# Explicit first and last step lists for each engine around a two-layer graph-attention kernel

**Trace summary.** The page is one execution under the profiler, slowest core; times in us unless marked ns, Lnnn a source line. Parts: engine busy times, 40 slices in busy tenths (PEclk is TensorE's granted clock), DMA queues, the critical chain, the costliest instruction groups (busy, mean ns, idle before and its releaser), DMA issues.

```text
span 1329.5 us, 33333 instructions
## 1 busy us (share of the span) xinstructions
PE 1270.0 (96%) x10511; PEld 923.1 (69%) x10511; DVE 1208.7 (91%) x4399; ACT 1251.7 (94%) x3699; POOL 909.0 (68%) x1104
## 2 busy tenths in 40 slices
PE   5789999999999999999999999999999999999974
PEld 3557777777777777777777777777777767777642
DVE  4679999999999999999999999999999999999885
ACT  4569999999999999999999999999999999999975
POOL 2376677777667677766767776776777677677651
PEclk9899999999999999999999999999999999999986
DMA  5000000000000000000000000000000000000000
GB/s 159 13 15 3 27 25 16 27 27 28 15 27 25 16 27 27 27 16 27 18 24 27 28 17 26 25 16 27 27 28 16 27 25 16 27 27 16 14 13 24
DMA packets 29837, 33.74 MB, mean 25 GB/s; under 512 B 10464, under 2 KB 29664, under 8 KB 29664
## 3 DMA queue, kind: packets, MB, share of 16 engines
q1 hardware_dynamic: 29664, 31.62, 7.6%
HBM read 19.03 MB, written 12.58 MB: 24 GB/s over the span
## 4 chain that ended last, share of the span: by engine, by line
PE 89%; DVE 2%; issue 1%; ACT 1%; POOL 1%; POOLq 0%; DVEq 0%; ACTq 0%
PE job L487 27%; PE pt L570 19%; PE job L499 14%; PE unit L540 7%; PE job L637 7%; PE job L591 6%; PE job L475 4%; PE unit L561 3%; PE job L646 2%; PE job L483 1%; DVE unit L1016 1%; PE job L626 1%; DVE y L1022 0%; ACT p L761 0%; ACT pT L769 0%
## 5 line engine op out<-in xcount | busy, mean ns | idle before, releaser
L761 ACT ACTIVATE p<-y,min 128x256 f32<-128x256 f32 x768 | 394.8, 540 | 2.4 <-DVE min L1022 2.4
L1016 DVE SCALAR_TENSOR_TENSOR unit<-unit,s,dst 128x256 f32<-128x256 f32 x768 | 335.8, 482 | 12.6 <-DVE min L1022 0.5
L570 PE MATMUL pt<-ident,p 128*128 128x128 f32 x2304 | 333.6, 277 | 10.8 <-ACT pT L769 4.2
L487 PE MATMUL job<-w,h 128*128 128x384 f16 x1728 | 314.3, 328 | 6.3 <-DVE h L904 4.4
L570 PEld LDWEIGHTS pt<-ident,p 128*128 128x128 f32 x2304 | 271.1, 143 | 40.3 <-issue 12.2
L1022 DVE CUSTOM_DVE_ANT_0 y<-unit,mask 128x256 f32<-128x256 f32 x768 | 290.4, 414 | 0.0
L1147 POOL TENSOR_SCALAR p<-p,rec 128x256 f32<-128x256 f32 x384 | 177.0, 477 | 120.3 <-DVE rec L952 120.0
L487 PEld LDWEIGHTS job<-w,h 128*128 128x128 f16 x1728 | 169.8, 98 | 102.4 <-issue 7.4
L769 ACT ACTIVATE pT<-pt 128x512 f32<-128x512 f32 x384 | 232.5, 624 | 2.2 <-PE pt L570 2.2
L499 PE MATMUL job<-h,w 128*128 128x256 f16 x1728 | 216.3, 274 | 3.2 <-DVE h L904 3.2
L714 ACT ACTIVATE p<-y,min 128x256 f32<-128x256 f32 x384 | 190.6, 499 | 9.5 <-PE pt L570 8.8
(11 more groups left out here) (115 smaller groups left out, 2289.6 us busy)
## 6 DMA issues: line engine op xcount, KB each, us to landing
xb<-in_x_dram SPq DMA_DIRECT2D x32, 384.0 KB, 3.2
out_dram<-y SPq DMA_DIRECT2D x32, 384.0 KB, 2.5
pT<-in_w_all_dram SPq DMA_DIRECT2D x4, 576.0 KB, 7.4
adj_raw<-in_adj_dram SPq DMA_DIRECT2D x32, 64.0 KB, 1.9
prod<-in_w_all_dram SPq DMA_DIRECT2D x1, 576.0 KB, 5.5
p<-in_w_all_dram SPq DMA_DIRECT2D x1, 576.0 KB, 6.3
out_row<-in_bf_dram SPq DMA_DIRECT2D x1, 192.0 KB, 6.3
src_row<-in_w_src_dram SPq DMA_DIRECT2D x1, 192.0 KB, 6.5
```

The source lines that it names most:

```text
L487: last = mm(bank[:, 0:H], rows[:, i, c, t * P:(t + 1) * P], w16[:, w, j, c, :], start=n == 0, stop=(c, i, j) == (NC - 1, *TERMS[-1]))
L570: last = nc.tensor.transpose(pt_ps[u % 2][:, (2 * hh + kt) * P:(2 * hh + kt + 1) * P], probs[:, u % 3, hh, kt * P:(kt + 1) * P], ident[:])
L761: last = op(p1[:, u % 3, hh, :], y1[:, u % YB, hh, :], ACT.Exp, bias=min1[:, u, hh:hh + 1], scale=-1.0, accum_out=sum1[:, t, h:h + 1])
L1016: V.scalar_tensor_tensor(leaky[:, hh * T:(hh + 1) * T], bank[:, hh * T:(hh + 1) * T], s8[par][:, t, h:h + 1], dst5[:, c % 2, hh, :], ALU.a ...
```

**Starting point.**

| | before |
|---|---|
| median of three runs | 1330.54 us (1330.3 to 1330.57) |
| the profiled execution: its time / its span | 1331.37 us / 1329.5 us |
| PE busy | 1270.0 us, 96% |
| ACT busy | 1251.7 us, 94% |
| DVE busy | 1208.7 us, 91% |
| POOL busy | 909.0 us, 68% |
| mean granted clock of TensorE | 0.984 |
| bytes read / written in HBM | 19.03 MB / 12.58 MB |

**Task.**

```python
# x (32, 256, 384) f32, adj (32, 256, 256) bool; every batch is independent
h = jnp.maximum(_layernorm(x), 0.0)
# layer 0: 6 heads of 64
q, k, v = heads(h @ Wq + bq), heads(h @ Wk + bk), heads(h @ Wv + bv)
probs = softmax(q @ k.T / sqrt(64) + where(adj, 0.0, -9e15))
x = x + (probs @ v) @ Wf + bf
h = jnp.maximum(_layernorm(x), 0.0)
# layer 1: 12 heads of 32
hh = einsum("bnd,ade->bane", h, W)
attn = leaky(tanh(hh) @ w_src + (tanh(hh) @ w_dst).T)        # slope 0.2
attn = softmax(where(adj, attn, -999.0))
out = elu(attn @ hh + b)
gate = sigmoid(h @ H_w.T + H_b)
return x + gate * out + (1.0 - gate) * h
```

**Patch.**

`STARTING` and `ENDING` give each engine a list of single steps (step, index, batch; in `ENDING` the batch is counted back from the last one). `sequence` joins them: the starting list, then the unchanged table for the rounds 3 to NB-3, then the ending list. `walk` and `Count` both read `sequence`. The pieces of the weights' preparation become steps of their own in the starting list (`SUM_W`, `HIGH_W`, `LOW_W`, `LARGEST`, `SCALES`, `GATE_BIAS`, `BIAS_V`, `LOAD_W` and others). They get semaphores of their own in place of counts of one shared chain. `make_pick` on POOL moves ahead of the walk, and `GATES` waits for the `SKIP` of the batch before. The diff, cut; `...` stands for what is left out:

```diff
+STARTING = {
+    "PE": steps("""
+        SUMS_T 0 0, SPREAD 0 0, BIAS_V 0 0, LN_T0 0 0, SUMS_T 1 0, LN_T0 1 0, SPREAD 1 0, Q 0 0, K 0 0,
+        SUMS_T 2 0, Q 1 0, QK 0 0, Q 2 0, K 1 0, SPREAD 2 0, K 2 0, QK 1 0, V 0 0, V 1 0, LN_T0 0 1, PT0 0 0,
+        PT0 1 0, LN_T0 1 1, QK 2 0, Q 0 1, Q 1 1, PT0 2 0, K 0 1, PT0 3 0, K 1 1, PT0 4 0, PT0 5 0, PV0 0 0,
+        PV0 1 0, QK 0 1, OUT0 0 0, OUT0 1 0, QK 1 1, Q 2 1, K 2 1, V 0 1, LN_T1 0 0, LN_T1 1 0, QK 2 1, PT0 0 1,
+        HEADS 0 0, HEADS 1 0, V 1 1, PT0 1 1, LN_T0 0 2, PT0 2 1, GATE 0 0, LN_T0 1 2, GATE 1 0, Q 0 2, PT0 3 1,
...
+    """),
...
+ENDING = {
+    "PE": steps("""
+        QK 0 0, GATE 1 1, PT1 9 2, QK 1 0, PT1 10 2, PT1 11 2, QK 2 0, PT0 0 0, PV1 0 2, DST_T 0 1, PT0 1 0,
+        DST 0 1, PV1 1 2, PT0 2 0, PT0 3 0, DST 1 1, PV0 0 0, PT0 4 0, PT0 5 0, OUT_T 0 2, OUT_T 1 2, PT1 0 1,
+        PV0 1 0, DST 2 1, DST 3 1, PT1 1 1, OUT0 0 0, OUT0 1 0, PT1 2 1, PT1 3 1, DST 4 1, LN_T1 0 0, PT1 4 1,
+        LN_T1 1 0, HEADS 0 0, HEADS 1 0, DST 5 1, GATE 0 0, PT1 5 1, PT1 6 1, GATE 1 0, PT1 7 1, PT1 8 1,
+        PV1 0 1, PT1 9 1, DST_T 0 0, PT1 10 1, DST 0 0, DST 1 0, PT1 11 1, PT1 0 0, DST 2 0, PV1 1 1, PT1 1 0,
...
+FIRST, LAST = 3, 2
+
+def sequence(engine, n_batch):
+
+    order = list(STARTING[engine])
+    for n in range(FIRST, n_batch - LAST):
+        order += [(step, idx, n - LAG[phase]) for phase, step, idx in ORDERS[engine]]
+    return order + [(step, idx, n_batch - 1 - back) for step, idx, back in ENDING[engine]]
...
-        def walk(eng, order, parts, after={}):
-
-
-            for n in range(-2, NB + 3):
-                for phase, step, idx in order:
-                    b = Batch(n - LAG[phase])
-                    if step in parts and 0 <= b.ref < NB:
-                        parts[step](b, b.ref % 2, idx)
-                if n in after:
-                    after[n]()
+        def walk(engine, parts):
+
+            for step, idx, ref in sequence(engine, NB):
+                b = Batch(ref)
+                parts[step](b, b.ref % 2, idx)
...
-                    if b.ref == 0 and (step, p) == ("Q", 0):
-                        sums_transposed(1)
-                    if b.ref == 0 and (step, p) == ("K", 0):
-                        largest_spread(1)
...
-                if b.ref == 0 and k == 1:
-                    sum_weight(WF)
-                    sum_weight(WV)
...
-                if b.ref == 0 and i == 0:
-                    low_weight(WH)
-                    low_weight(WG)
...
+                if b.ref >= 1:
+                    pool.wait_ge(s_skip, n_skip.after(b.back(1), "SKIP"))
                 G.tensor_scalar(gate[par][:], gtanh[:], 0.5, 0.5, ALU.mult, ALU.add)
```

More of the change, by code:

```diff
@@ L67, in steps @@
 def steps(text):
-    return [(phase, step, int(idx)) for phase, step, idx in (entry.split() for entry in text.split(","))]
+    entries = [entry.split() for entry in text.split(",")]
+    return [tuple(int(part) if part.isdigit() else part for part in entry) for entry in entries]
+STARTING = {
[5 more added lines that the diff above has]
+        HEADS 0 0, HEADS 1 0, V 1 1, PT0 1 1, LN_T0 0 2, PT0 2 1, GATE 0 0, LN_T0 1 2, GATE 1 0, Q 0 2, PT0 3 1,
+        Q 1 2, DST_T 0 0, PT0 4 1, DST 0 0, K 0 2, PT0 5 1, PV0 0 1, DST 1 0, PV0 1 1, K 1 2, PT1 0 0, PT1 1 0,
+        DST 2 0, OUT0 0 1, OUT0 1 1, V 0 2, PT1 2 0, K 2 2, DST 3 0, PT1 3 0, PT1 4 0, V 1 2, LN_T1 0 1,
+        LN_T1 1 1, DST 4 0, PT1 5 0, PT1 6 0, DST 5 0, HEADS 0 1, HEADS 1 1, PT1 7 0, Q 2 2, GATE 0 1, PT1 8 0,
+        PT1 9 0, QK 0 2, GATE 1 1, PT1 10 0, PT1 11 0, QK 1 2, PV1 0 0, DST_T 0 1, PT0 0 2, QK 2 2, DST 0 1,
+        PT0 1 2, PV1 1 0, PT0 2 2, LN_T0 0 3, PT0 3 2, LN_T0 1 3, PT0 4 2, DST 1 1, PV0 0 2, Q 0 3, K 0 3,
+        PT0 5 2, DST 2 1, Q 1 3, DST 3 1, PT1 0 1, PV0 1 2, OUT_T 0 0, PT1 1 1, OUT_T 1 0, OUT0 0 2, PT1 2 1,
+        OUT0 1 2, V 0 3, PT1 3 1, DST 4 1, PT1 4 1, K 1 3, K 2 3, PT1 5 1, V 1 3, DST 5 1, LN_T1 0 2, LN_T1 1 2,
+        PT1 6 1, Q 2 3, PT1 7 1, HEADS 0 2, HEADS 1 2, GATE 0 2, PT1 8 1, QK 0 3, LN_T0 0 4, PT1 9 1, PT1 10 1,
+        QK 1 3, GATE 1 2, PT1 11 1, QK 2 3, PV1 0 1, LN_T0 1 4, PT0 0 3, DST_T 0 2, PV1 1 1, DST 0 2, PT0 1 3,
+        PT0 2 3, Q 0 4, OUT_T 0 1, PT0 3 3, K 0 4, OUT_T 1 1, DST 1 2, DST 2 2, PT0 4 3, PV0 0 3, PT0 5 3,
+        PT1 0 2, V 0 4, PV0 1 3, K 1 4, DST 3 2, PT1 1 2, OUT0 0 3, PT1 2 2, OUT0 1 3, PT1 3 2, Q 1 4, PT1 4 2,
+        DST 4 2, Q 2 4, V 1 4, PT1 5 2, LN_T1 0 3, PT1 6 2, LN_T1 1 3, K 2 4, DST 5 2, HEADS 0 3, HEADS 1 3,
+        PT1 7 2, GATE 0 3, PT1 8 2
+    """),
+    "ACT": steps("""
+        SUM_W 0 0, SUM_W 1 0, HIGH_W 0 0, SUM_W 2 0, SUM_W 3 0, HIGH_W 1 0, LN_T0 0 0, LN_T0 1 0, SUM_W 4 0,
+        SUM_W 5 0, Q 0 0, HIGH_W 2 0, Q 1 0, HIGH_W 3 0, EXP0 0 0, EXP0 1 0, Q 2 0, V 0 0, EXP0 2 0, LN_T0 0 1,
+        V 1 0, LN_T0 1 1, EXP0 3 0, PT0 0 0, EXP0 4 0, Q 0 1, PT0 1 0, EXP0 5 0, PT0 2 0, PT0 3 0, Q 1 1,
+        HIGH_W 4 0, PT0 4 0, PT0 5 0, PV0 0 0, PV0 1 0, EXP0 0 1, HIGH_W 5 0, EXP0 1 1, Q 2 1, EXP0 2 1,
+        LN_T1 0 0, LN_T1 1 0, V 0 1, HEADS 0 0, HEADS 1 0, PT0 0 1, V 1 1, LN_T0 0 2, EXP0 3 1, EXP0 4 1,
+        GATE 0 0, LN_T0 1 2, EXP0 5 1, PT0 1 1, PT0 2 1, GATE 1 0, PT0 3 1, Q 0 2, SCALED 0 0, Q 1 2, PT0 4 1,
+        PT0 5 1, EXP1 0 0, PV0 0 1, SCALED 1 0, EXP1 1 0, PV0 1 1, SCALED 2 0, EXP1 2 0, EXP1 3 0, PT1 0 0,
+        PT1 1 0, EXP1 4 0, PT1 2 0, V 0 2, SCALED 3 0, PT1 3 0, PT1 4 0, EXP1 5 0, V 1 2, EXP1 6 0, LN_T1 0 1,
+        LN_T1 1 1, SCALED 4 0, PT1 5 0, SCALED 5 0, EXP1 7 0, EXP1 8 0, HEADS 0 1, HEADS 1 1, PT1 6 0, PT1 7 0,
+        EXP1 9 0, EXP1 10 0, PT1 8 0, Q 2 2, EXP1 11 0, PT1 9 0, EXP0 0 2, PT1 10 0, GATE 0 1, GATE 1 1,
+        EXP0 1 2, EXP0 2 2, PT1 11 0, PT0 0 2, EXP0 3 2, SCALED 0 1, EXP0 4 2, PT0 1 2, PT0 2 2, LN_T0 0 3,
+        PT0 3 2, LN_T0 1 3, SCALED 1 1, EXP0 5 2, EXP1 0 1, PV0 0 2, PT0 4 2, Q 0 3, EXP1 1 1, SCALED 2 1,
+        PT0 5 2, Q 1 3, EXP1 2 1, PV0 1 2, PT1 0 1, SCALED 3 1, EXP1 3 1, PT1 1 1, EXP1 4 1, PT1 2 1, EXP1 5 1,
+        ELU_RELU 0 0, PT1 3 1, V 0 3, ELU_EXP 0 0, SCALED 4 1, EXP1 6 1, EXP1 7 1, PT1 4 1, PT1 5 1, V 1 3,
+        LN_T1 0 2, LN_T1 1 2, SCALED 5 1, EXP1 8 1, PT1 6 1, Q 2 3, PT1 7 1, EXP1 9 1, HEADS 0 2, HEADS 1 2,
+        EXP1 10 1, PT1 8 1, EXP1 11 1, LN_T0 0 4, PT1 9 1, PT1 10 1, GATE 0 2, EXP0 0 3, EXP0 1 3, EXP0 2 3,
+        GATE 1 2, PT1 11 1, LN_T0 1 4, PT0 0 3, EXP0 3 3, SCALED 0 2, PT0 1 3, PT0 2 3, EXP0 4 3, Q 0 4,
+        EXP0 5 3, PT0 3 3, SCALED 1 2, PT0 4 3, SCALED 2 2, EXP1 0 2, PV0 0 3, PT0 5 3, EXP1 1 2, EXP1 2 2,
+        V 0 4, PV0 1 3, PT1 0 2, EXP1 3 2, SCALED 3 2, PT1 1 2, ELU_RELU 0 1, EXP1 4 2, PT1 2 2, EXP1 5 2,
+        ELU_EXP 0 1, Q 1 4, PT1 3 2, EXP1 6 2, PT1 4 2, Q 2 4, SCALED 4 2, V 1 4, LN_T1 0 3, LN_T1 1 3, PT1 5 2,
+        PT1 6 2, EXP1 7 2, SCALED 5 2, EXP1 8 2, HEADS 0 3, PT1 7 2, EXP1 9 2, HEADS 1 3
+    """),
+    "DVE": steps("""
+        STATS0 0 0, COLUMNS 0 0, LARGEST 0 0, SCALES 0 0, LOW_W 0 0, LARGEST 1 0, LN_T0 0 0, LN_T0 1 0,
+        LOW_W 1 0, STATS0 0 1, SCALES 1 0, BIAS_ROW 0 0, K 0 0, LOW_W 2 0, SCORES0 0 0, LARGEST 2 0,
+        SCORES0 1 0, K 1 0, LOW_W 3 0, NORMP0 0 0, K 2 0, SCORES0 2 0, NORMP0 1 0, SCALES 2 0, GATE_BIAS 0 0,
+        NORMP0 2 0, SCORES0 3 0, LN_T0 0 1, LN_T0 1 1, SCORES0 4 0, SCORES0 5 0, NORMP0 3 0, NORMP0 4 0,
+        NORMP0 5 0, K 0 1, STATS0 0 2, GATE_BIAS 1 0, SCORE_ROWS 0 0, K 1 1, PV0 0 0, PV0 1 0, SCORES0 0 1,
+        OUT0 0 0, STATS1 0 0, OUT0 1 0, NORMP0 0 1, STATS1 1 0, AGGREGATE1 0 0, SCORES0 1 1, SCORES0 2 1,
+        LOW_W 4 0, K 2 1, NORMP0 1 1, LN_T1 0 0, LN_T1 1 0, SCORES0 3 1, SCORES0 4 1, NORMP0 2 1, LOW_W 5 0,
+        SKIP_H 0 0, GATE_BIAS 2 0, LN_T0 0 2, SCORES0 5 1, STATS0 0 3, NORMP0 3 1, NORMP0 4 1, LN_T0 1 2,
+        SCORE_SUM 0 0, DST_T 0 0, NORMP0 5 1, SCORES1 0 0, K 0 2, SCORES1 1 0, PV0 0 1, SCORES1 2 0, PV0 1 1,
+        SCORES1 3 0, K 1 2, SCORES1 4 0, OUT0 0 1, OUT0 1 1, STATS1 0 1, STATS1 1 1, AGGREGATE1 0 1,
+        SCORES1 5 0, SCORES1 6 0, K 2 2, SCORES1 7 0, LN_T1 0 1, LN_T1 1 1, SCORES1 8 0, SCORES1 9 0,
+        SCORES1 10 0, SCORES1 11 0, SCORES0 0 2, SCORES0 1 2, RECIP1 0 0, SCORE_SUM 0 1, SCORES0 2 2,
+        NORMP0 0 2, SCORES0 3 2, NORMP0 1 2, STATS0 0 4, DST_T 0 1, PV1 0 0, NORMP0 2 2, SCORES0 4 2,
+        NORMP0 3 2, SCORES0 5 2, PV1 1 0, NORMP0 4 2, SCORES1 0 1, LN_T0 0 3, LN_T0 1 3, SCORES1 1 1,
+        NORMP0 5 2, SCORES1 2 1, PV0 0 2, SCORES1 3 1, K 0 3, SCORES1 4 1, PV0 1 2, OUT_T 0 0, SCORES1 5 1,
+        OUT_T 1 0, SKIP_H 0 1, OUT0 0 2, SCORES1 6 1, OUT0 1 2, STATS1 0 2, STATS1 1 2, AGGREGATE1 0 2,
+        SCORES1 7 1, K 1 3, K 2 3, SCORES1 8 1, FINISH 0 0, LN_T1 0 2, LN_T1 1 2, SCORES1 9 1, SCORES1 10 1,
+        FINISH 1 0, SCORES1 11 1, SCORES0 0 3, LN_T0 0 4, SCORES0 1 3, RECIP1 0 1, SCORES0 2 3, SCORE_SUM 0 2,
+        NORMP0 0 3, SCORES0 3 3, SCORES0 4 3, NORMP0 1 3, NORMP0 2 3, PV1 0 1, SCORES0 5 3, DST_T 0 2,
```

(164 more changed lines are left out.)

50 lines of the change are left out of this document (12 added, 38 removed).

**Outcome.** The edit saved 1.3% of the run time.

The changed kernel takes 1313.96 us (median of 4 runs, 1311.49 to 1315.13) against 1330.42 us in the runs of the kernel before beside it: a ratio of 0.9874, 95% interval 0.9857 to 0.9891, or 16.5 us less. The profiled execution took 1314.09 us with a span of 1312.0 us. The engines do the same work: DVE is busy for 1208.4 us against 1208.7 before, ACT for 1251.8 against 1251.7, PE for 1268.4 against 1270.0, so nearly all of the difference is time in which they waited.

A forecast was written before the change was run, and what follows sets the result against it. In the steady rounds TensorE was taken as busy without a gap, ScalarE for 19.31 of 20 us. Head and tail gains gave 1330.5 - 10 - 6 = 1314.5 us, rounded to 1314; range 1304 to 1323 us.

The forecast's parts named there:

- The steady rounds: Between head and tail: their table is unchanged, so their pace was expected to stay, with no gain credited.
- The idle time of TensorE from 20 to 80 us: Head: TensorE idles 3.8, 4.8 and 6.1 us, together 14.6 us; 10 us of it credited as gain.
- batch 0's dependencies: Head: expected to keep the rest of TensorE's 14.6 us idle time, beyond the 10 us credited.
- the first 20 us: Start of the head: TensorE idles 14.5 us while weights and first batch arrive; left alone, no gain credited.
- batch 1's first attention, ahead of batch 0's output projection: Head: QK 0 of batch 1 directly behind batch 0's PV0 gives independent work for the holes; part of the 10 us.
- The tail: 1260 to 1300 us: early attention and heads of the last batch should cover ScalarE and VectorE waits; 6 us credited.
- The way to a slower kernel: Head: a batch 1 step ahead of a late batch 0 step holds up everything behind; 1338 us, slower chance 0.07.

**Why the total was right and its parts were not.**

The main cause of the 16.5 us lies in the first 80 us, which gave 12 to 14 of them, and it is two things. The larger one is that pieces of the weights' preparation left batch 0's chain: the split of the gate's bias, which held VectorE from 60.6 to 68.2 us between batch 0's second norm and its use, and the low parts of two weights, 2.74 us between two halves of its first attention's output. With only the ending lists changed the kernel took 1327.8 us; with these pieces moved as well, in the old order of steps, it took 1320.7 us, 7.1 us less. Two of TensorE's waits for VectorE fell from 6.9 to 1.4 us there. Putting the pieces back into the changed kernel, together with the high parts of the two weights on ScalarE, cost 10.8 us. The other one is the new order of the batches' steps, together with the early pieces of the preparation and the earlier `pick` on GpSimd, which were not tried apart: 3.0 us with the late preparation in its old places (1327.8 to 1324.8; the traces of these two show 1.6 us at batch 20), 6.7 us with it moved (1320.7 to 1314.0). That the two help each other is not shown, since the moves in the old and in the new order were not the same: the 10.8 us hold a wait of 1.9 us behind ScalarE's two high parts and one of 5.1 us behind batch 1's scores, which in the new order queue behind the gate's bias too; the 7.1 us hold neither.

- The steady rounds were expected to keep their pace. Right: one step per batch comes 14.1 us earlier in batch 5 and 13.9 in batch 29.
- The idle time of TensorE from 20 to 80 us, 14.6 us, was named as what can be gained. Right: 2.7 us of it are left, so 12.0 us were won. Only 10 were credited, since batch 0's dependencies were thought to keep the rest; the same step in mid-kernel came 14.0 us earlier, and the starting lists alone took 12.3 us off by the medians. That is 2 to 4 us too little. Some of the idle time was not a dependency of batch 0 at all but other work put in front of it. The 2 us between 12.0 and 14.0 were not taken apart: from 40 to 80 us the granted clock of TensorE was also 1.00 instead of 0.91, and the first 20 us, which the forecast left alone, took in six matmuls of the preparation (the bias of V) that had taken 2.1 us at 22.6 us before.
- The cause given for it was batch 1's first attention, ahead of batch 0's output projection, as work for the holes. This step failed in that it was half of the story: with the early attention kept and only the late preparation back at its old places, 10.8 us were lost. The trace before had the answer: TensorE's waits of 2.5 and 4.4 us were ended by VectorE and one of 2.1 us by ScalarE, and what each of these had done just before was the weights' preparation. The forecast counted the holes and did not ask for each what ended it. That the early attention counts too is argued, not shown: holding it back in the new lists lost 16.3 us, all of the gain, but also upset lists that had been made around it.
- The tail was credited with 6 us, for waits that would be covered. It gave 3.6 us in the two traces; the ending lists were worth 2.5 us alone and 4.1 us on top of the starting lists (1318.0 to 1314.0). This term was mis-sized. The gap on VectorE between the second-layer scores of the last two batches did shrink, from 10.5 to 6.1 us (`SCORES1` start to start, 1279.09 to 1289.54 before, 1267.45 to 1273.57 after). But the stretch of scores of the last batch but one grew from 24.8 to 28.0 us: the last batch's heads now stand on TensorE ahead of their last matmul, and VectorE waited 2.06 us behind them. ScalarE's idle time in the stretch looked at (1260 to 1300 us, and 14 us earlier after the change) fell only from 7.0 to 5.0 us.
- The way to a slower kernel, that a list in order holds up what stands behind a late step, was seen once: with batch 1's first attention held back in the new lists the kernel took 1330.3 us, as much as before the change.

So the 1314 us came out by luck: 2 to 4 us too little in the head and 2 to 3.5 us too much in the tail nearly cancelled.

**What to carry to other kernels.**

In the head of a pipeline, look at each wait of the bounding engine and at what the engine that ended it did just before: one-time work behind a step of the first batch is on that batch's chain, even if the engine that does it has idle time a few us earlier. Move such pieces into that earlier idle time first; here VectorE had idled 6.8 us just ahead, and five list entries gave 7.1 us. Then reorder the batches; here the new order gave 3.0 us with the late preparation still in the chain and 6.7 us with it out.
